# A recommendation tower on one core: field 26 of every second tile looked up on TensorE, a third chunk of sums on VectorE, two fields of one tile fetched by SyncE

## The chip, the core and the metric

The kernel runs on one NeuronCore of a Trainium2 chip. The core has five engines, each with its own instruction queue: TensorE (PE in the profile, its weight loads PEld), VectorE (DVE), ScalarE (ACT), GpSimd (POOL) and SyncE (SP, here only an issuer of DMAs). The metric is the device time of one execution in microseconds.

## What is computed

2048 samples each have 32 ids, one for each of 32 embedding tables of 16 floats a row. Fifteen tables are large (six of 12,500 rows, nine of 125,000), ten have 1250 rows and seven have 1000. The reference, cut to what matters:

```python
e = stack([tbl_f[ids[:, f]] for f in range(32)], axis=1)      # [2048, 32, 16]
z = sum(e[:, row, :] * e[:, col, :], axis=2)                  # all 496 pairs of fields
h = concatenate([z, dense_ctx], axis=1)                       # 496 + 16 = 512 columns
h = maximum(h @ W_top1 + b_top1, 0)                           # 512 -> 512
h = maximum(h @ W_top2 + b_top2, 0)                           # 512 -> 256
y = h @ W_top3                                                # 256 -> 1
```

All of it is fp32.

## The kernel before, in words

The samples are cut into 16 tiles of 128, one sample to a partition. A tile needs its 32 rows of 16 floats in `emb`; VectorE multiplies pairs of fields into `prod` (496 pairs of 16 floats); the 16 floats of each pair are added up; and the 512 columns of the result, turned so that they lie on partitions (`zT`, four chunks of 128), go through three layers on TensorE.

**Where the rows of `emb` come from.** The 17 small tables (17 fields) lie in SBUF. They are looked up by matmuls: `look_up` (L626 to L641) multiplies a one-hot matrix of ids with the table, cut into three bf16 parts, and a first matmul with `far_ten` or `far_eight` pushes the wrong candidates down, so that VectorE's maximum (`pick`, L456 to L466) leaves the right row. The fields are looked up in six rounds, `ROUNDS`; a round writes one of two banks and VectorE picks it. The rows of the 15 large fields are fetched by GpSimd with an indirect DMA for each field and tile (L363), 16 x 15 = 240 gathers, issued in the order of the tiles from the beginning. `GROUPS = [7, 5, 3]` are the large fields in the order in which VectorE multiplies them.

**How the 512 columns are summed.** The first three chunks of 128 pairs are added by TensorE: `sum_chunk` (L650 to L657) accumulates 16 transposing matmuls. The remaining 112 pairs are added by VectorE with `sum_pairs` (L508 to L512) in two reductions, of 22 and of 90 pairs, into `z_last`, and one transposing matmul turns them (`turn`, L659 to L664).

**The order of the work** is written out by hand: each engine has a function `window(t, ...)` that is called for each tile, twelve of the sixteen calls in a hardware loop over pairs of tiles. TensorE's window t (L694 to L725) does the third chunk of tile t-1 (`sum_chunk(t - 1, ..., 2, ...)`), turns its sums, runs the layers of tiles t-2 and t-1, looks up four rounds for tile t+1 and two for t+2, and does chunks 0 and 1 of tile t. VectorE's window t (L514 to L550) multiplies the pairs of tile t and picks the look-ups of tile t+1. ScalarE's window makes the one-hot matrices of tile t+2 (`distances`, `onehots`), copies `emb` into a bank that VectorE reads, and evicts the layers. SyncE (L284 to L333) loads the tables, weights and ids, and later one block of ids (`load_gids`) and one of dense columns (`load_dense`) for each tile. Semaphores join the queues; of those that matter here, `z_summed` is VectorE's last sum of a tile, `looked` a round of look-ups, `picked` its pick, `made` a step of products.

Of the kernel before, what the change touches and what calls it, by code (L numbers as in the profile page):

```python
# [5 lines left out]
P = 128  # L6
# [19 lines left out]
SMALL = [f for f in range(F) if VOCABS[f] == 1250] + [f for f in range(F) if VOCABS[f] == 1000]  # L26
LARGE = [f for f in range(F) if f not in SMALL]
FIELDS = SMALL + LARGE
S = len(SMALL)
TENS = sum(VOCABS[f] == 1250 for f in SMALL)  # L30
EIGHTS = S - TENS


ROWS = 125
CANDS = [VOCABS[f] // ROWS for f in SMALL]
# [8 lines left out]
PARTS = 3  # L44
SUB = 16
# [22 lines left out]
TURN_SUMS = 3  # L68
SUM_AT = TURN_SUMS * P
N_SUMS = N_PAIRS - SUM_AT  # L70

# [41 lines left out]
def dlrm_tower(nc, dense, ids, small_ids, ids_dram, tables, w1, b1, w2, b2, w3, out):  # L113
    with ExitStack() as ctx:
# [11 lines left out]
        ids_flat = sb("ids_flat", [P, S, SUB], I32)  # L126
        groups_int = sb("groups_int", [P, S, SUB], I32)
        groups_f16 = sb("groups_f16", [P, S, SUB], F16)
        gids = sb("gids", [P, 2, S * P], F16)
# [10 lines left out]
        field_int = sb("field_int", [P, TENS, SLOTS], I32)  # L140
        place_int = sb("place_int", [P, TENS * SLOTS], I32)
        same_field = sb("same_field", [P, TENS * SLOTS])
        same_place = sb("same_place", [P, TENS * SLOTS])
        others = sb("others", [P, TENS * SLOTS], BF16)
        far_ten = sb("far_ten", [P, TENS * D * SLOTS], BF16)
# [4 lines left out]
        mask = sb("mask", [P, TILES, S * SLOTS], BF16)  # L150
# [56 lines left out]
        onehot_made = sem("onehot_made")  # L207
        looked = sem("looked")
        picked = sem("picked")
        wrapped = sem("wrapped")  # L210
        landed = [[sem(f"landed{g}_{i}") for i in range(2)] for g in range(len(GROUPS))]
        last_landed = [sem(f"last_landed{i}") for i in range(len(LAST_PIECES))]
# [17 lines left out]
        scratch = ids_dram[0:1, :, :].rearrange("k f b -> (k f b)")  # L230
# [46 lines left out]

        block = ctx.enter_context(nc.Block())

        def load_tables(eng, r, skip=0, count=None):  # L280
            first, n = ROUNDS[r]
            for i in range(first + skip, first + (count or n)):
                rows = tables[SMALL[i]].rearrange("(p x) d -> p (x d)", x=CANDS[i])
                at = slice(CAND_AT[i] * D, CAND_AT[i + 1] * D)  # L284
                eng.dma_start(tab[0:EVEN, at], rows[0:EVEN, :]).then_inc(tab_loaded[r], 16)  # L285
                eng.dma_start(tab[EVEN:ROWS, at], rows[EVEN:ROWS, :]).then_inc(tab_loaded[r], 16)  # L286

        @block.sync
        def _(sp):
# [6 lines left out]

            def load_dense(t):
# [3 lines left out]
            sp.wait_ge(groups_steps, 4)  # L301
            sp.dma_start(scratch.rearrange("(p x) -> p x", p=P), groups_f16[:].rearrange("p f n -> p (f n)")
                         ).then_inc(groups_stored, 16)
            load_tables(sp, 2)
            load_tables(sp, 4, 0, 2)
# [11 lines left out]
            sp.dma_start(b2_sb[:], b2).then_inc(w_loaded, 16)  # L317
            sp.wait_ge(first_onehot, 1)
            load_gids(2)
            for t in range(2, TILES):  # L320
# [15 lines left out]
        def _(pool):  # L336
            nc.gpsimd.iota(row_int[:], pattern=[[1, 1]], base=0, channel_multiplier=1).then_inc(iotas_made, 1)
            nc.gpsimd.iota(cand_int[:], pattern=[[1, SLOTS]], base=0, channel_multiplier=0).then_inc(iotas_made, 1)
            nc.gpsimd.iota(field_int[:], pattern=[[1, TENS], [0, SLOTS]], base=0, channel_multiplier=0
                           ).then_inc(iotas_made, 1)  # L340
            nc.gpsimd.iota(place_int[:], pattern=[[1, TENS * SLOTS]], base=0, channel_multiplier=0
# [7 lines left out]
            for t in range(TILES):  # L349
                if t == 1:  # L350
                    pool.wait_ge(ids_loaded, 16)
                for g, n in enumerate(GROUPS):
                    if t >= 2:
                        pool.wait_ge(landed[g][t % 2], t // 2 * 16 * n)
# [14 lines left out]
        def _(dve):  # L369
# [25 lines left out]
            for far, fields, n in ((far_ten, TENS, SLOTS), (far_eight, EIGHTS, CANDS[TENS])):  # L395
# [6 lines left out]
            nc.vector.tensor_scalar(groups_int[:, 0:TENS, :], ids_flat[:, 0:TENS, :], 6554, None, ALU.mult  # L402
                                    ).then_inc(groups_steps, 1)
            nc.vector.tensor_scalar(groups_int[:, TENS:S, :], ids_flat[:, TENS:S, :], 3, None,
                                    ALU.logical_shift_right).then_inc(groups_steps, 1)
            dve.wait_ge(groups_steps, 2)
            nc.vector.tensor_scalar(groups_int[:, 0:TENS, :], groups_int[:, 0:TENS, :], 16, None,
                                    ALU.logical_shift_right).then_inc(groups_steps, 1)
            dve.wait_ge(groups_steps, 3)
            nc.vector.tensor_copy(groups_f16[:], groups_int[:]).then_inc(groups_steps, 1)  # L410

            def candidates(first, end, steps):
# [13 lines left out]
                for at0, fields, cand in ((0, SMALL[0:TENS], of_ten), (TENS, SMALL[TENS:S], of_eight)):  # L426
# [31 lines left out]
            def pick(t, r, look_bank=None):  # L458
# [7 lines left out]
                    AX.X, ALU.max).then_inc(picked, 1)  # L466

# [46 lines left out]
            def window(t, place, lands, before=1, look=True, last=False):  # L514
# [6 lines left out]
                dve.wait_ge(landed[0][place], lands * 16 * GROUPS[0])  # L521
                group_with_before(t, 0, 0, GROUPS[0]).then_inc(made, 1)
                if look:
                    pick(t + 1, 2)
                    pick(t + 1, 3)
                dve.wait_ge(e_copied, copies_done(t, 1))
                if before > 0:

                    dve.wait_ge(summed, chunks_done(t - 1, TURN_SUMS - 1))
# [4 lines left out]
                dve.wait_ge(landed[1][place], lands * 16 * GROUPS[1])  # L534
# [10 lines left out]
                sum_pairs(t, place, SUM_AT, PAIR_AT[5])  # L545
# [6 lines left out]
            def last_fields(t, place):  # L552
# [14 lines left out]
                sum_pairs(t, place, SUM_AT, PAIR_AT[5] + row2)  # L567
# [21 lines left out]
            with dve.Fori(0, (TILES - 4) // 2) as j:  # L589
                window(2 * j + 2, 0, j + 2, before=2)  # L590
                window(2 * j + 3, 1, j + 2, before=2)
            window(TILES - 2, 0, TILES // 2, before=2)
# [14 lines left out]
        def _(pe):  # L607
            n_masks = len(runs_of(SMALL[0:TENS])) + len(runs_of(SMALL[TENS:S]))
# [414 lines left out]
```

## Time and profile before

| | us |
|---|---|
| three runs, median (lowest to highest) | 598.27 (597.36 to 598.54) |
| the profiled execution, its own time | 597.35 |
| its span in the trace | 595.5 |
| busy: TensorE / VectorE / ScalarE / GpSimd | 284.9 / 250.7 / 146.4 / 236.1 |

The span is what the trace covers; the execution's own time has 1.85 us around it. Shares of busy time over the whole span hide that the kernel has two parts, one up to about 339 us and one behind it, in which the engines have quite different loads; the stretches have to be read one by one. An instruction's row in the timeline gives its start, its duration, its engine, line, operation and tiles, and in brackets how long the engine sat idle before it and what ended that.

### The profile page before, as it was taken

The numbers are of one execution on the slowest core, as the hardware profiler recorded it, in microseconds if no ns is written. First come the engines' busy times: TensorE is split into PE (matmuls) and PEld (weight loads), VectorE is DVE, ScalarE is ACT, GpSimd is POOL, SyncE is SP. The second block draws the span as 40 slices with busy tenths as digits, with TensorE's granted clock in tenths as the row PEclk, the third lists the DMA queues.
The fourth block names the chain that finished last, engine by engine and source line by source line (L and its number), as shares of the span: only waits on it lengthen the run. The fifth ranks groups of instructions, "written<-read, shape, count | busy, mean of one in ns | idle before, by whom it ended". The sixth has DMA issues, their size and how long they took to land.

```text
span 595.5 us, 7424 instructions
## 1 busy us (share of the span) xinstructions
PE 284.9 (48%) x2748; PEld 262.8 (44%) x2748; DVE 250.7 (42%) x326; ACT 146.4 (25%) x311; POOL 236.1 (40%) x250
## 2 busy tenths in 40 slices
PE   4210010010000002000301299999999999999998
PEld 1100000000000002000300289999999999999987
DVE  6100100000000004000100299988888889988973
ACT  5110100000000003000000165555445544555222
POOL 6777777777777777777770000000000000000000
PEclk9655555555555555555655599999999999999999
DMA  6600200000000000000000011111100111110000
GB/s 153 193 7 7 44 7 7 7 7 7 6 6 8 7 7 6 6 6 6 6 6 1 0 41 39 39 40 38 38 22 16 37 38 38 38 38 1 2 2 1
DMA packets 19036, 14.51 MB, mean 24 GB/s; under 512 B 9727, under 2 KB 16461, under 8 KB 19022
## 3 DMA queue, kind: packets, MB, share of 16 engines
q1 hardware_dynamic: 10284, 11.69, 6.5%
q0 software_dynamic: 7680, 1.98, 4.6%
q10 hardware_dynamic: 1058, 0.66, 0.4%
q8 instruction: 8, 0.13, 0.1%
q14 instruction: 6, 0.05, 0.0%
HBM read 14.24 MB, written 0.08 MB: 24 GB/s over the span
## 4 chain that ended last, share of the span: by engine, by line
PE 42%; another core or an unknown queue 38%; issue 13%; DVE 3%; SPq 1%; ACT 1%; DMA 1%; ACTq 0%; DVEq 0%
PE bank L656 15%; PE bank L676 9%; PE bank L638 8%; PE bank L685 5%; PE bank L635 3%; PE bank L692 1%; DVE emb L463 1%; DVE prod L473 1%; SPq L285 1%; PE bank L773 1%; DMA tab<-tbl 1%; SPq L286 1%; DVE mask L431 1%; PE bank L621 0%
## 5 line engine op out<-in xcount | busy, mean ns | idle before, releaser
L363 POOL DMA_INDIRECT emb<-tbl,idx x240 | 234.9, 979 | 75.2 <-issue 74.2
L463 DVE TENSOR_REDUCE emb<-bank 128x480 f32 (+5 forms) x96 | 55.1, 588 | 313.5 <-remote 264.3
L638 PE MATMUL bank<-parts,onehot 125*128 125x160 bf16 (+1 forms) x816 | 87.3, 235 | 84.2 <-issue 84.2
L635 PE MATMUL bank<-far_ten,named_ten 100*128 100x160 bf16 x160 | 38.9, 243 | 161.1 <-issue 128.5
L638 PEld LDWEIGHTS bank<-parts,onehot 125*128 125x128 bf16 x816 | 66.1, 101 | 91.6 <-issue 91.2
L656 PE MATMUL bank<-ident,prod 128*128 128x128 f32 x768 | 98.1, 282 | 0.0
L482 DVE TENSOR_TENSOR prod<-emb,bank 128x1904 f32<-128x1904 f32 (+5 forms) x51 | 94.1, 1849 | 0.0
L656 PEld LDWEIGHTS bank<-ident,prod 128*128 128x128 f32 x768 | 91.9, 196 | 0.0
L635 PEld LDWEIGHTS bank<-far_ten,named_ten 100*128 (+1 forms) x160 | 16.0, 100 | 167.9 <-issue 134.7
L676 PE MATMUL bank<-zT,w_sb 128*128 128x128 f32 x480 | 63.6, 276 | 1.3 <-ACT zT L875 1.3
L676 PEld LDWEIGHTS bank<-zT,w_sb 128*128 128x128 f32 x480 | 58.2, 192 | 1.8 <-ACT zT L875 1.8
L853 ACT COPY emb<-emb (+1 forms) x16 | 4.8, 299 | 174.6 <-issue 153.6
L635 PE MATMUL bank<-far_eight,named_eight 70*128 70x128 bf16 x112 | 25.6, 228 | 35.5 <-issue 35.5
L473 DVE TENSOR_TENSOR prod<-bank,emb 128x2176 f32<-128x2176 f32 x16 | 38.8, 2424 | 8.8 <-ACT bank L861 8.0
L881 ACT ACTIVATE h1T<-bank,b_sb 128x128 f32<-128x128 f32 x60 | 22.1, 368 | 73.2 <-PE bank L676 73.2
L847 ACT ACTIVATE onehot<-distance,one 125x1152 bf16<-125x1152 bf16 (+1 forms) x30 | 35.8, 1195 | 0.0
L510 DVE TENSOR_REDUCE z_last<-prod 128x22 f32<-128x352 f32 (+3 forms) x32 | 34.8, 1087 | 2.2
L837 ACT ACTIVATE distance<-gids,minus_row 125x1152 bf16<-125x1152 f16 (+1 forms) x30 | 34.4, 1194 | 0.1
L685 PE MATMUL bank<-h1T,w_sb 128*128 128x128 f32 x240 | 29.2, 275 | 0.0
L685 PEld LDWEIGHTS bank<-h1T,w_sb 128*128 128x128 f32 x240 | 28.0, 192 | 0.0
L635 PEld LDWEIGHTS bank<-far_eight,named_eight 70*128 (+1 forms) x112 | 11.1, 99 | 36.5 <-issue 36.5
L868 ACT COPY bank<-emb 128x112 f32 (+3 forms) x32 | 7.7, 242 | 67.6 <-issue 63.0
(71 smaller groups left out, 143.0 us busy)
## 6 DMA issues: line engine op xcount, KB each, us to landing
gids<-small_ids_f SPq DMA_DIRECT2D x16, 544.0 KB
emb<-tbl,idx POOLq DMA_INDIRECT x240
w_sb<-w SPq DMA_DIRECT2D x1, 1024.0 KB
w_sb<-w SPq DMA_DIRECT2D x1, 512.0 KB
tab<-tbl SPq DMA_DIRECT2D x7, 56.0 KB
tab<-tbl SPq DMA_DIRECT2D x5, 70.0 KB
tab<-tbl ACTq DMA_DIRECT2D x5, 70.0 KB
z_last<-dense SPq DMA_DIRECT2D x16, 8.0 KB
```

What stands on the lines that cost most here:

```text
L363: nc.gpsimd.indirect_dma_start(emb[:, t, at:at + D], None, tables[f], bass.IndirectOffsetOnAxis(ap=idx[:, t, f:f + 1], axis=0)).then_inc(d ...
L463: nc.vector.tensor_reduce(emb_at(t, SMALL_PLACE + first, n).rearrange("p a x -> p (a x)"), bank[:, from_bank, 0:width_of(r)].rearrange("p ...
L473: nc.vector.tensor_tensor(prod[:, 0:PAIR_AT[1] * D].rearrange("p (k x) -> p k x", k=SHIFTS), strided(bank[:, E_BANK, 0:S * D], [[0, SHIFTS ...
L482: return nc.vector.tensor_tensor(prod[:, at * D:(at + n * a) * D].rearrange("p (j i d) -> p j i d", j=n, d=D), strided(emb_at(t, PLACES[g] ...
L510: nc.vector.tensor_reduce(z_last[:, place, first - SUM_AT:end - SUM_AT], prod[:, first * D:end * D].rearrange("p (a d) -> p a d", d=D), AX ...
L635: nc.tensor.matmul(look, named[0:rows, bass.ts(t, P)], far[0:rows, field * w:(field + 1) * w], start=True, stop=False)
L638: mm = nc.tensor.matmul(look, onehot[:, place, i, :], parts[:, k, CAND_AT[i] * D:CAND_AT[i + 1] * D], start=False, stop=(k == PARTS - 1))
L656: mm = nc.tensor.matmul(bank[:, Z_BANK + place, c * P:(c + 1) * P], v[:, d, :], ident[:], start=(d == 0), stop=(d == D - 1), is_transpose= ...
L676: mm = nc.tensor.matmul(bank[:, H1_BANK + n % 2, 0:P], w1_sb[:, c, n * P:(n + 1) * P], zT[:, place, c, :], start=(c == 0), stop=(c == CHUN ...
L685: mm = nc.tensor.matmul(bank[:, H2_BANK, m * P:(m + 1) * P], w2_sb[:, c, m * P:(m + 1) * P], h1T[:, c, :], start=(c == 0), stop=(c == H1 / ...
L837: nc.scalar.activation(distance[:, first * P:(first + n) * P].rearrange("p (f j n) -> p f j n", f=n, n=SUB), gids[0:ROWS, place, :].rearra ...
L847: nc.scalar.activation(onehot[:, place, first:first + n, :].rearrange("p f b -> p (f b)"), distance[:, first * P:(first + n) * P], ACT.Rel ...
```

## The change

1. **Seven gathers go to TensorE.** For the tiles 3, 5, ... 15, field 26 (12,500 rows) is no longer gathered. Its table is kept in SBUF as ten slices of 1250 rows in fp32 (`table`, 800 KB, loaded by SyncE at the start). ScalarE makes one one-hot matrix for each slice in fp32 (`apart`, `onehot_slices`, two activations over 1280 columns for such a tile), TensorE adds one `far_ten` matmul and ten fp32 matmuls of 160 columns to round 3 of the look-ups, and VectorE picks them with a reduction of its own (`pick_sliced`). They stand in the windows of the even tiles 2, 4, ... 14.
2. **The third chunk goes from TensorE to VectorE.** `TURN_SUMS` is 2 instead of 3: the first of VectorE's two reductions has 150 pairs instead of 22, and TensorE turns two blocks of sums instead of one. For the last two tiles the third chunk stays on TensorE.
3. **Two gathers go to SyncE.** Fields 30 and 31 of tile 14 are fetched row by row: for each of 128 samples SyncE loads the two ids into registers and issues two DMAs of 64 bytes; 11 samples before tile 2, 9 after the loads of each tile from 2 to 14 (`fetch`).
4. The loads of ids for a tile are issued one place later in SyncE's order (`load_gids(t + 2)` behind `load_dense(t)`), and a block of slice ids (`load_sids`) is added for each second tile.

GpSimd is left with 231 gathers.

```diff
-TURN_SUMS = 3
+TURN_SUMS = 2
+FETCHES = [11] + [9] * (FETCHED_TILE - 1)
...
+            def fetch(k):
+                first = sum(FETCHES[:k])
+                for b in range(first, first + FETCHES[k]):
+                    _, rows = nc.values_load_multi_w_load_instructions(
+                        idx[b:b + 1, FETCHED_TILE, FETCHED[0]:FETCHED[0] + len(FETCHED)],
...
+                    for i, (f, row_of) in enumerate(zip(FETCHED, rows)):
+                        at = (PLACES[1] + i) * D
+                        sp.dma_start(emb[b:b + 1, FETCHED_TILE, at:at + D], tables[f][bass.ds(row_of, 1), :]
+                                     ).then_inc(fetched[i], 16)
...
             for t in range(2, TILES):
-                if t + 1 < TILES:
-                    sp.wait_ge(distance_made, stretches_done(t - 1, len(STRETCHES) - 1))
-                    load_gids(t + 1)
                 sp.wait_ge(summed, chunks_done(t - 2, CHUNKS - 1))
                 load_dense(t)
+                if t + 2 < TILES:
+                    sp.wait_ge(distance_made, stretches_done(t, len(STRETCHES) - 1))
+                    load_gids(t + 2)
+                    if t % 2 == FIRST_SLICED % 2:
+                        sp.wait_ge(slices_apart, sliced_before(t + 2))
+                        load_sids(t + 2)
+                if t <= FETCHED_TILE:
+                    fetch(t - 1)
...
                     for i in range(n):
                         f = FIELDS[GROUP_AT[g] + i]
+                        if f == SLICED and t >= FIRST_SLICED and t % 2 == FIRST_SLICED % 2:
+                            continue
+                        if t == FETCHED_TILE and f in FETCHED:
+                            continue
...
+            def pick_sliced(t):
+                at = SLICED_COL
+                nc.vector.tensor_reduce(
+                    emb_at(t, PLACES[0], 1).rearrange("p a x -> p (a x)"),
+                    bank[:, LOOK_BANK + SLICED_ROUND % 2, at:at + SLOTS * D].rearrange("p (x c) -> p x c", c=SLOTS),
+                    AX.X, ALU.max)
...
                     pick(t + 1, 2)
+                    if apart:
+                        dve.wait_ge(looked, rounds_done(t + 1, SLICED_ROUND))
+                        pick_sliced(t + 1)
                     pick(t + 1, 3)
...
-                sum_pairs(t, place, SUM_AT, PAIR_AT[5])
+                sum_pairs(t, place, SUM_AT + turned * P, PAIR_AT[5])
...
+                if apart and r == SLICED_ROUND:
+                    look = bank[:, to_bank, SLICED_COL:SLICED_COL + SLOTS * D]
+                    at = TEN_FIELDS.index(SLICED) * SLOTS * D
+                    nc.tensor.matmul(look, named_ten[0:ten_rows, bass.ts(t, P)],
+                                     far_ten[0:ten_rows, at:at + SLOTS * D], start=True, stop=False)
+                    for k in range(SLICES):
+                        mm = nc.tensor.matmul(look, sliced[:, k, :],
+                                              table[:, k, :].rearrange("p (c d) -> p d c", d=D),
+                                              start=False, stop=(k == SLICES - 1))
                 mm.then_inc(looked, 1)
...
-            def turn_sums(t, place, loads):
+            def turn_sums(t, place, loads, turned=False):
                 pe.wait_ge(z_summed, sums_done(t, SUMS - 1))
+                if not turned:
+                    turn(place, 2)
                 pe.wait_ge(dense_loaded[place], loads * 16)
                 turn(place, 3)
...
                 if before > 0:
-                    sum_chunk(t - 1, 1 - place, 2, GROUP1_STEP)
                     turn_sums(t - 1, 1 - place, loads)
```

How the order changes, at two places. First TensorE, the first instructions of its window in the loop (REGISTER_ALU and ISA rows set registers or carry a wait). Before:

```order
L656 MATMUL bank<-ident,prod 128x128 [waits made]
L656 MATMUL bank<-ident,prod 128x128 x15
L667 ISA
L668 ISA [waits z_summed]
L663 MATMUL bank<-ident,z_last 128x128 [waits dense_loaded0]
L682 REGISTER_ALU [waits y_copied]
L685 MATMUL bank<-h1T,w_sb 128x128 [waits h1_done]
```

and now:

```order
L772 MATMUL bank<-ident,z_last 128x128 [waits z_summed]
L779 ISA
L772 MATMUL bank<-ident,z_last 128x128 [waits dense_loaded1]
L793 ISA [waits y_copied]
L796 MATMUL bank<-h1T,w_sb 128x128 [waits h1_done]
```

The 16 matmuls of the third chunk are gone, and the window now begins with the wait for VectorE's last sum.

Second VectorE, in an even window, between the products of the first group and the first circle: the picks of rounds 2 and 3. Before:

```order
L463 TENSOR_REDUCE emb<-bank 128x32
L460 REGISTER_ALU
L463 ISA [waits looked]
L463 TENSOR_REDUCE emb<-bank 128x32
L526 REGISTER_ALU
L529 REGISTER_ALU [waits e_copied]
L530 ISA [waits summed]
L491 ISA [waits z_summed]
```

and now:

```order
L544 TENSOR_REDUCE emb<-bank 128x32
L615 REGISTER_ALU
L551 ISA [waits looked]
L551 TENSOR_REDUCE emb<-bank 128x16
L544 ISA [waits looked]
L544 TENSOR_REDUCE emb<-bank 128x32
L618 REGISTER_ALU
L623 ISA [waits e_copied]
L579 ISA [waits z_summed]
```

A reduction into 16 columns has come in between the two, behind a wait for the whole of round 3, and the wait for a summed chunk behind them is gone.

## Rows read from the trace of the kernel before

**Rows 1.** The page: its span, and GpSimd and TensorE's clock in 40 slices.

```profile
span 595.5 us, 7424 instructions
...
POOL 6777777777777777777770000000000000000000
PEclk9655555555555555555655599999999999999999
```

**Rows 2.** Timeline of GpSimd, two gathers near the start and the last two.

```profile
28.20 0.95 POOL L363 DMA_INDIRECT emb<-tbl,idx  x1 [0.30 <-issue]
29.45 0.95 POOL L363 DMA_INDIRECT emb<-tbl,idx  x1 [0.30 <-issue]
...
309.63 1.09 POOL L363 DMA_INDIRECT emb<-tbl,idx  x1 [0.30 <-issue]
311.03 1.09 POOL L363 DMA_INDIRECT emb<-tbl,idx  x1 [0.30 <-issue]
```

**Rows 3.** Timeline of TensorE where its slow part ends.

```profile
337.33 0.27 PE L635 MATMUL bank<-far_eight,named_eight 70*128 70x128 bf16 x1 [2.54 <-issue]
...
339.43 0.37 PE L638 MATMUL bank<-parts,onehot 125*128 125x128 bf16 x2 [0.43 <-issue]
```

**Rows 4.** Busy time by stretch: us, then each engine; clock, DMA share, GB/s last.

```profile
313.00:337.00 24.00, 2.23 (x9) 0.94 (x9) 2.97 (x3) 0.00 (x0) 0.00 (x0) 0.50 0.00 0
...
383.50:399.60 16.10, 16.10 (x172) 15.67 (x170) 14.50 (x17) 8.46 (x19) 0.00 (x0) 1.00 0.12 38
...
560.00:596.00 36.00, 31.79 (x290) 29.73 (x287) 21.48 (x29) 9.13 (x32) 0.00 (x0) 1.00 0.00 1
```

**Rows 5.** Timeline of one window around its start: VectorE, TensorE, a copy of ScalarE.

```profile
456.06 1.65 DVE L510 TENSOR_REDUCE z_last<-prod 128x90 f32<-128x1440 f32 x1
...
458.43 2.42 DVE L473 TENSOR_TENSOR prod<-bank,emb 128x2176 f32<-128x2176 f32 x1 [0.72 <-ACT bank L861]
...
459.80 0.27 PE L663 MATMUL bank<-ident,z_last 128*128 128x128 f32 x1
...
459.91 1.95 PE L685 MATMUL bank<-h1T,w_sb 128*128 128x128 f32 x16
460.27 0.56 ACT L875 COPY zT<-bank 128x512 f32<-128x512 f32 x1
460.77 1.21 DVE L463 TENSOR_REDUCE emb<-bank 128x480 f32 x2
...
461.90 2.13 DVE L482 TENSOR_TENSOR prod<-emb,bank 128x1904 f32<-128x1904 f32 x1
...
464.09 1.05 DVE L463 TENSOR_REDUCE emb<-bank 128x320 f32 x2
...
464.28 1.88 PEld L656 LDWEIGHTS bank<-ident,prod 128*128 128x128 f32 x16
```

**Rows 6.** VectorE by line and shape, 351 to 560 us: busy, mean ns, idle before.

```profile
L510 DVE TENSOR_REDUCE z_last<-prod 128x90 f32<-128x1440 f32 x13 | 21.5, 1653 | 0.4
L463 DVE TENSOR_REDUCE emb<-bank 128x320 f32 x24 | 11.8, 492 | 1.8 <-PE bank L638 0.2
...
L510 DVE TENSOR_REDUCE z_last<-prod 128x22 f32<-128x352 f32 x13 | 6.8, 520 | 1.6
```

**Rows 7.** The chain that ended last: start, us, what; x is passes.

```profile
351.86 1.84 PE bank L656 x16
353.70 0.89 PE bank L676 x8
```

**Rows 8.** Timeline of SyncE's DMA issues in one window and the first of the next.

```profile
460.11 0.33 SPq L298 DMA_DIRECT2D z_last<-dense  x1
460.48 0.44 SPq L294 DMA_DIRECT2D gids<-small_ids_f  x1
476.20 0.33 SPq L298 DMA_DIRECT2D z_last<-dense  x1
```

**Rows 9.** DMA issues: count, size, median us to landing.

```profile
idx<-ids ACTq DMA_DIRECT2D x1, 16.0 KB, 2.0
```

More of the change, by code:

```diff
@@ L44 @@
 PARTS = 3
+SLICES = VOCABS[SLICED] // (ROWS * SLOTS)
+SLICED_ROUND, SLICED_COL = 3, 320
+FIRST_SLICED = 3
 SUB = 16
@@ L512, in sum_pairs, with window @@
                                         AX.X, ALU.add).then_inc(z_summed, 1)
-            def window(t, place, lands, before=1, look=True, last=False):
+            def window(t, place, lands, before=1, look=True, apart=False, turned=False, fetch=False, last=False):
                 small_products(t, before > 0)
@@ L533, in window @@
                     return
-                dve.wait_ge(landed[1][place], lands * 16 * GROUPS[1])
+                if fetch:
+                    dve.wait_ge(landed[1][place], 16 * (lands * GROUPS[1] - len(FETCHED)))
+                    for field in fetched:
+                        dve.wait_ge(field, 16 * P)
+                else:
+                    dve.wait_ge(landed[1][place], lands * 16 * GROUPS[1])
                 group_with_before(t, 1, 0, GROUPS[1]).then_inc(made, 1)
@@ L631, in look_up @@
                     w = CANDS[i] * D
-                    named, far, field, rows = ((named_ten, far_ten, i, TENS * SLOTS) if i < TENS else
+                    named, far, field, rows = ((named_ten, far_ten, i, ten_rows) if i < TENS else
                                                (named_eight, far_eight, i - TENS, EIGHTS * SLOTS))
@@ L648, in look_up_rounds @@
                     pe.wait_ge(picked, rounds_done(t, r) - 2)
-                    look_up(t, place, r)
+                    if apart is not None and r == SLICED_ROUND:
+                        pe.wait_ge(slices_made, apart + 1)
+                    look_up(t, place, r, apart=apart is not None)
             def sum_chunk(t, place, c, step):
@@ L694, in layer3, with window @@
                 mm.then_inc(y_ready, 1)
-            def window(t, place, loads, before=2, look=True, ahead=True):
+            def window(t, place, loads, before=2, look=True, ahead=True, apart=None):
                 if before > 0:
-                    sum_chunk(t - 1, 1 - place, 2, GROUP1_STEP)
                     turn_sums(t - 1, 1 - place, loads)
@@ L892, in copy_y, with window @@
                 nc.scalar.copy(y[0:1, bass.ts(t, P)], bank[0:1, H2_BANK, Y_COL:Y_COL + P]).then_inc(y_copied, 1)
-            def window(t, place, loads, before=2, look=True, ahead=True):
+            def window(t, place, loads, before=2, look=True, ahead=True, slices=None):
                 if ahead:
@@ L908, in window @@
                 copy_group(t, 0, GROUP0_STEP)
+                if slices is not None:
+                    apart(t + 2, slices)
                 if before == 0:
@@ L916, in window @@
                     copy_named(2)
+                if slices is not None:
+                    onehot_slices(slices)
                 copy_group(t, 1, GROUP1_STEP)
```

145 lines of the change are left out of this document (101 added, 44 removed).

## The prediction

> **What bounds the kernel now.** I read the page first [rows 1]: GpSimd is busy in the first 21 of 40 slices and not afterwards, and TensorE's granted clock stands at 0.5 up to two slices later (1.2 GHz of 2.4) and at full afterwards. So there are two kernels in one, and I read them apart.
>
> The first is the stretch of the gathers. GpSimd issues one every 1.25 us at the start and every 1.40 us at the end, the last at 311.03 [rows 2]. In this stretch no engine is busy: between 313 and 337 us TensorE executed 9 matmuls, with a clock of 0.50, and VectorE three instructions [rows 4]. TensorE's matmuls are 0.27 us long and preceded by 2.54 us in which nothing released them [rows 3]; they come one by one until about 339 us, 26 us after the last gather. What ends this stretch is therefore the number of gathers: 240 x 1.40 = 336 us, and it ends where that product says, not where GpSimd is done issuing.
>
> The second is the steady part. In one window of it (16.10 us) TensorE is busy 16.10, VectorE 14.50, ScalarE 8.46, at a full clock [rows 4]. TensorE is the bound; VectorE has 1.6 us of slack. The VectorE groups repeat 13 times in 209 us [rows 6], one window each 16.09 us. Windows 1 to 14 lie in this part, then some 32 us of end.
>
> **The change part by part.**
>
> *Nine gathers fewer.* Nine times 1.40 us, if the stretch goes on ending with the gathers: -12.6. Bounds: 9 x 1.25 = 11.3, by the spacing at the start [rows 2], and 0, if something else holds the stretch. I take -12.6, as the end of the stretch matches the later spacing. TensorE executes some nine matmuls fewer inside the stretch and does them behind it: +0.5.
>
> *The longer sum of VectorE.* The first reduction grows from 22 to 150 pairs, so from 352 to 2400 elements. Two sizes stand in [rows 6]: 1653 ns for 1440, 520 ns for 352, that is 1.041 ns an element; 2400 give 2.65 us, **+2.13** a window. It stands in windows 0 to 13. VectorE's slack was 1.6, so it becomes the bound: 14.50 + 2.13 + 0.1 of gaps between instructions = **16.73** a window against 16.09. Of its idle time now, 0.72 us stand ahead of the first product, behind ScalarE's copy [rows 5], which follows TensorE's look-ups; the rest is of the same kind. With TensorE no longer the bound I let all of it go. Bounds: it goes, 0; it stays, +1.6 less the 0.1.
>
> *The third chunk off TensorE.* 16 passes, 1.84 us [rows 7], go; one more turn comes, 0.12 as the ones of 0.1 to 0.15 that are spaced so in [rows 5]. On TensorE this frees 1.72 us in every window; since VectorE is now the bound, it buys nothing by itself. In the order of TensorE the turn of the sums is now first: what used to be done while VectorE's last sum was still running now waits behind it.
>
> *The slices on TensorE.* Ten fp32 matmuls of 160 columns and one `far_ten`. The nearest row is layer 1: 8 passes, 0.89 us, for four fp32 matmuls of 128 columns [rows 7], so 0.224 each and 0.28 for 160 columns: **2.8 + 0.07**. Their moving side is read with a stride of 16 floats (`p (c d) -> p d c`). Rows bound this from both sides: the chunk sums also read a strided operand, as weights, and pay 0.115 a pass against 0.111 [rows 7], nearly nothing; no row shows a strided moving side, and the upper end is a pass that takes twice as long: 5.6. Lower end: 160 columns cost no more than 128, 2.24. I take 2.8.
>
> *Where the slices stand.* They are in round 3, and VectorE waits for this round in the middle of its window, between the products of the first group and the first circle. Both engines start from the same event, VectorE's last sum. VectorE then does the small products (2.42), two picks, the 1904 products and the pick of round 2: from 458.43 to 464.09 + 0.49 is **6.15 us** [rows 5, 6]. TensorE turns two blocks (0.24), then does layer 2, a piece of layer 1, layer 3 and rounds 2 and 3; from 459.91 to 464.28 this took 4.37 [rows 5]; then 2.87 of slices: 7.48. The signal goes over twice, to TensorE and back; a hand-over of that kind is 0.20 in [rows 5] (turn done at 460.07, ScalarE's copy at 460.27) and for the way back I take 0.3, an estimate from the same row: **8.0 us**. So VectorE waits 8.0 - 6.15 = 1.85 in each even window, and nothing stands behind it in its queue that could go ahead. The pick itself has 160 elements: 492 ns for 320 [rows 6], less 160 at the sums' 1.04 ns, give 0.33; I take 0.25, as picks in a row overlap a little (the two of 480 end to end in 1.21 with the next row 1.13 behind their start [rows 5]). An even window: 16.73 + 0.25 + 1.9 = **18.9**.
>
> *The other edits.* ScalarE gets two activations over 1280 columns, some 2.8 us (by its copy of 512 columns in 0.56 [rows 5]); it is busy 8.46 of 16.1 [rows 4], and they stand behind work that VectorE reads late, so 0; without that cover they would delay the copy of the first group by that much in the even windows. The 800 KB table is loaded inside the stretch, where all transfers have 300 us: 0. The ids of a tile are asked for a window earlier than TensorE needs them: 0.
>
> *SyncE's rows.* Each row is one load of two ids and two DMA issues. SyncE's issues take 0.33 to 0.44, and one follows the other after 0.37 us, without waiting until the first has landed; from 460.92 to 476.20 SyncE has nothing to do [rows 8]. That is 15.3 us for nine rows now, and some 17 (a mean window of 17.8 less its other issues) in the longer windows, **1.87 us a row**. Two issues cost 0.8; the load of the ids is not in the trace. Below it costs 0, above as much as a whole small transfer, 2.0 [rows 9]: a row is 0.8 to 2.8. I take 1.65, as a load of 8 bytes inside the core is far less than a transfer from outside: 9 x 1.65 = 14.9, hidden. If a row costs more than 1.87, SyncE falls behind by 9 times the excess a window and all ids come late (a rival, below). By the Trainium skill, DMA: Bandwidth & Descriptors, section Latency and other measured facts, the floor of such a load is 600 ns; an estimate from that is 1.4 us a row, hidden as well; no row here shows it. The same page, Rules for kernel authors, speaks against this edit: many small transfers should be made into one, as one under 64 KB is mostly overhead, and its section on the anatomy of a DMA puts that overhead at about 2 us each. Were it paid by SyncE, 18 issues would be 36 us a window and the kernel some 240 us slower; the issues 0.37 us apart [rows 8] say that the issuer doesn't pay it.
>
> *The sum.* -12.6 + 0.5 (stretch), +2.1 (tile 0's longer sum, behind the stretch), 7 odd windows x (16.73 - 16.09) = +4.5, 7 even windows x (18.9 - 16.09) = +19.7 (window 14 keeps its third chunk on TensorE and has the slices there, which are about as much), +1 at the end, where the third chunk of tile 14 stays but its order moves. Together **+15.2**. The profiled execution had a span of 595.5 [rows 1] and took 597.35; that becomes 612.6. It stood 0.9 below the median, 598.27, so for the median I say **614**.
>
> **The rivals.** A measurement of this kernel can tell some 0.2 per cent, 1.2 us, from no change.
> - *SyncE is late.* If a row costs 2.1 us, nine take 18.9 us and SyncE's window with its other issues 19.9, against a mean of 17.8: 13 x 2.1 = 27 us more, about 641; below 1.87 us nothing changes. For it: the load isn't in the trace. Chance 0.15.
> - *The strided slices cost double,* 5.6 us: 7 x 2.8 = 20 more, 634. For it: no row has a strided moving side; against it: the strided weights cost nothing [rows 7]. Chance 0.12.
> - *VectorE takes its longer sum for nothing: faster.* If the longer sum costs no more than the 1.6 us of slack, or the idle time in front of TensorE is what makes it late, TensorE with 1.72 less in odd windows and 1.15 more in even ones sets the pace, and the order lets round 3 come early enough. Then 14 windows change by -0.6 to +0.3, and the -12.6 stays: 582 to 590. It is decided by the sum's cost: 1.5 us or less instead of 2.13, and by a round 3 that is ready 6.15 us behind the sum. Against it: the two sizes in [rows 6] leave little room, and 4.37 + 2.87 is longer than 6.15 by the rows alone. Chance 0.10.
> - *The stretch does not shorten,* because what runs to 339 us isn't the gathers: +27.8 in place of +15.2, about 627. Against it: 240 x 1.40. Chance 0.05.
> - The clock could fall, as TensorE is only 88 per cent busy then; but between 560 and 596 it was busy 31.79 of 36 at 1.00 [rows 4]. I give this nothing by itself.
>
> **How the numbers follow.** My forecast (VectorE is the bound, and waits for the sliced round) has 0.58. Its own range: slices at 2.24, -4; the idle times staying, up to +10; the stretch at 11.3, +1.3: 607 to 626. The range over all reaches down towards the fast rival and up to the doubled slices and a slightly late SyncE: **599 to 636**. Faster 0.10, within 0.2 per cent 0.05, slower 0.85.
>
> **What would show it.** Right: the gathers number 231 and TensorE's slow part ends at 325 to 328; VectorE's first sum takes 2.6 to 2.7 us; odd windows of 16.7, even ones of 18.9, where VectorE's longest idle time stands ahead of the pick of 160 elements and is ended by TensorE's sliced matmuls, 10 of them in some 2.8 us; SyncE idle at the end of each window. Wrong: windows of 16 us or less, a slow part that ends where it did, ScalarE or VectorE waiting for ids or fetched rows, slices of 0.5 us each.

## The result, and the profile after

The changed kernel takes 637.56 us (median of 8 runs, 636.51 to 638.29) against 597.57 before: ratio 1.0665, with a 95% interval of 1.0653 to 1.0676. It is slower, as forecast, by 40 us where 15 were expected; the time lies 1.6 us above the upper end of the range. The profiled execution took 637.76, with a span of 636.0 against 595.5 [rows 1].

The page after the change: its span, GpSimd and TensorE's clock in 40 slices.

```profile
span 636.0 us, 8222 instructions
...
POOL 6777777777777777776000000000000000000000
PEclk9655555555555555556567999998989998999999
```

Two things differ from [rows 1]. The stretch with a clock of 0.5 is shorter, and behind it the clock isn't at full everywhere: three slices of 8 tenths stand among the nines, where before there was none below 9 once it had risen.

Timeline of TensorE where its slow part ends, after the change; [rows 3] answer to it.

```profile
325.50 0.27 PE L736 MATMUL bank<-parts,onehot 125*128 125x128 bf16 x1 [1.11 <-issue]
326.90 0.27 PE L736 MATMUL bank<-parts,onehot 125*128 125x128 bf16 x1 [1.13 <-issue]
326.96 0.31 PE L733 MATMUL bank<-far_eight,named_eight 70*128 70x128 bf16 x1
```

From 326.96 on no idle time stands ahead of a matmul any more. Before, that was at 339.43 to 339.49, so the slow part is 12.5 us shorter.

Now the steady part, cut at the start of VectorE's second sum (L598 with 1440 elements, L510 before), which stands at the end of each tile's window; window 1 begins at that of tile 0. Before, the stretches are 16.08 to 16.11 us from window 5 on and all at a clock of 1.00 ([rows 4] hold one window). The first is shorter, and TensorE isn't busy throughout in it:

```profile
345.95:359.97 14.02, 12.96 (x139) 12.48 (x137) 13.95 (x16) 7.41 (x14) 0.00 (x0) 1.00 0.13 42
```

After the change, with the columns of [rows 4]:

```profile
375.10:391.85 16.75, 14.61 (x154) 13.97 (x154) 16.32 (x16) 10.89 (x21) 0.00 (x0) 1.00 0.11 35
391.85:413.72 21.87, 20.07 (x175) 18.15 (x175) 16.58 (x18) 8.68 (x19) 0.00 (x0) 1.00 0.12 41
413.72:430.47 16.75, 14.61 (x154) 13.97 (x154) 16.32 (x17) 10.89 (x21) 0.00 (x0) 1.00 0.12 34
430.47:453.96 23.49, 21.70 (x175) 19.77 (x175) 16.66 (x17) 8.56 (x19) 0.00 (x0) 0.93 0.12 38
...
532.83:550.85 18.02, 16.25 (x154) 15.62 (x154) 16.44 (x16) 10.88 (x21) 0.00 (x0) 0.91 0.10 31
```

Windows of odd tiles take 16.75 us, as forecast (16.73), and VectorE is busy 16.32 of them. Windows of even tiles take 21.87 instead of 18.9. And two even windows of 23.5 and one odd window of 18.02 have a mean clock of 0.93 and 0.91.

The groups of TensorE's sliced matmuls (345 to 590 us) and of two reductions of VectorE (360 to 580 us), with the columns of [rows 6]:

```profile
L745 PE MATMUL bank<-table,sliced 125*128 125x160 f32 x120 | 33.6, 448 | 0.0
```

```profile
L598 DVE TENSOR_REDUCE z_last<-prod 128x150 f32<-128x2400 f32 x11 | 29.2, 2653 | 1.4
...
L551 DVE TENSOR_REDUCE emb<-bank 128x160 f32 x6 | 2.0, 325 | 30.1 <-PE bank L745 30.1
```

Six sliced rounds are 120 passes and 33.6 us: 5.6 us a round and 0.28 a pass. VectorE stood idle for 30.1 us ahead of the six picks of a slice, 5.0 each, and TensorE's sliced matmuls ended it. The long sum takes 2.653 us.

How one of these waits looks: VectorE's timeline of an even window at full clock.

```profile
510.97 1.65 DVE L598 TENSOR_REDUCE z_last<-prod 128x90 f32<-128x1440 f32 x1
512.53 2.42 DVE L561 TENSOR_TENSOR prod<-bank,emb 128x2176 f32<-128x2176 f32 x1
...
518.04 0.48 DVE L544 TENSOR_REDUCE emb<-bank 128x320 f32 x1
523.24 0.33 DVE L551 TENSOR_REDUCE emb<-bank 128x160 f32 x1 [4.71 <-PE bank L745]
```

From the end of the sum (512.62) to the pick is 10.6 us; VectorE was ready after 5.9. The idle 0.72 us ahead of the products of 2176 elements [rows 5] is gone.

Now the falls of the clock. TensorE's timeline at the start of an even window, and the same place in stretches of 1 us (columns of [rows 4]):

```profile
472.42 0.44 PE L772 MATMUL bank<-ident,z_last 128*128 128x128 f32 x2 [2.14 <-DVE z_last L598]
472.70 2.85 PE L796 MATMUL bank<-h1T,w_sb 128*128 128x128 f32 x16
```

```profile
472.00:473.00 1.00, 0.58 (x5) 0.58 (x6) 1.00 (x2) 1.00 (x2) 0.00 (x0) 1.00 0.00 0
473.00:474.00 1.00, 1.00 (x10) 1.00 (x9) 1.00 (x1) 0.81 (x2) 0.00 (x0) 0.81 0.03 3
474.00:475.00 1.00, 1.00 (x7) 1.00 (x6) 1.00 (x2) 0.00 (x0) 0.00 (x0) 0.50 0.58 184
475.00:476.00 1.00, 1.00 (x7) 1.00 (x7) 1.00 (x3) 0.42 (x2) 0.00 (x0) 0.50 0.94 287
476.00:477.00 1.00, 1.00 (x6) 0.95 (x5) 1.00 (x1) 0.21 (x1) 0.00 (x0) 0.50 0.94 365
477.00:478.00 1.00, 1.00 (x11) 0.59 (x10) 0.87 (x1) 0.75 (x2) 0.00 (x0) 0.98 0.17 62
```

TensorE had been idle for 2.14 us, waiting for VectorE's last sum; after it had begun to work again the granted clock fell from 1.00 to 0.50 (2.4 to 1.2 GHz), and the 16 passes of layer 2 took 2.85 us instead of the 1.95 in [rows 5]; in the stretch from 477 on it is back. Not each such wait is followed by a fall: other windows begin with waits of 1.79 and 2.15 us and stay at 1.00. The DMA traffic in the last two columns comes behind the fall (a share of 0.03 in the stretch in which it begins); the even window from 391.85 has it too, with a share of 0.77 to 0.84 between 396 and 399, and stays at 1.00.

SyncE's rows in one window, issued and ended:

```profile
456.56 0.42 SPq L331 DMA_DIRECT2D gids<-small_ids_f  x1
457.86 13.58 SPq L378 DMA_DIRECT2D emb<-tbl  x18
472.89 0.37 SPq L339 DMA_DIRECT2D z_last<-dense  x1
```

The last of these nine rows by itself:

```profile
470.77 0.67 SPq L378 DMA_DIRECT2D emb<-tbl  x2
```

It begins 12.91 us behind the first, which is 1.61 a row, with the load of the ids. From the first issue to the last the nine rows take 13.58 us, which leaves out the first row's load; in other windows it is up to 14.26.

**The sum in measured terms.** Up to the second sum of tile 0 the change saves 10.06 us (345.95 before, 335.89 after: 12.5 less, and the longer sum and the matmuls that were left over). From there to the same sum of tile 14 it costs 50.50 (222.57 before, 273.07 after). The end behind is equal within 0.1. That is +40.5.

### The profile page after: what moved, and what is told of

Its sections match the earlier page's. It is cut to its first block, busy times and chain, and to the rows that moved or that the text cites. A ratio compares the mean times of both kernels' runs of the same rounds, so it can differ in the third digit from the quotient of the medians.

```text
span 636.0 us, 8222 instructions
## 1 busy us (share of the span) xinstructions
PE 308.3 (48%) x2685; PEld 275.6 (43%) x2685; DVE 280.5 (44%) x334; ACT 165.2 (26%) x325; POOL 227.1 (36%) x241
## 4 chain that ended last, share of the span: by engine, by line
another core or an unknown queue 27%; issue 27%; PE 25%; DVE 15%; ACT 4%; DVEq 1%; SPq 1%; DMA 0%; ACTq 0%
PE bank L745 6%; DVE prod L570 5%; PE bank L765 4%; PE bank L787 4%; PE bank L796 3%; PE bank L736 3%; DVE z_last L598 3%; DVE prod L561 2%; DVE emb L544 2%; PE bank L733 1%; PE bank L803 1%; DVE prod L579 1%; PE bank L884 1%; PE bank L772 1%
## 5 line engine op out<-in xcount | busy, mean ns | idle before, releaser
L439 POOL DMA_INDIRECT emb<-tbl,idx x231 | 225.9, 978 | 72.4 <-issue 71.4
L733 PE MATMUL bank<-far_ten,named_ten 110*128 110x160 bf16 x160 | 39.7, 248 | 161.6 <-issue 129.3
L733 PEld LDWEIGHTS bank<-far_ten,named_ten 110*128 (+1 forms) x160 | 16.4, 102 | 166.4 <-issue 132.4
L765 PE MATMUL bank<-ident,prod 128*128 128x128 f32 x544 | 69.4, 282 | 0.0
L765 PEld LDWEIGHTS bank<-ident,prod 128*128 128x128 f32 x544 | 66.1, 196 | 1.0
L598 DVE TENSOR_REDUCE z_last<-prod 128x90 f32<-128x1440 f32 (+4 forms) x32 | 64.6, 2020 | 2.2
L745 PE MATMUL bank<-table,sliced 125*128 125x160 f32 x140 | 39.2, 448 | 0.0
L796 PE MATMUL bank<-h1T,w_sb 128*128 128x128 f32 x240 | 33.6, 300 | 0.0
L745 PEld LDWEIGHTS bank<-table,sliced 125*128 125x128 f32 x140 | 28.1, 205 | 8.0
L796 PEld LDWEIGHTS bank<-h1T,w_sb 128*128 128x128 f32 x240 | 31.5, 212 | 0.1
```

The costliest lines, as they stand in the source:

```text
L439: nc.gpsimd.indirect_dma_start(emb[:, t, at:at + D], None, tables[f], bass.IndirectOffsetOnAxis(ap=idx[:, t, f:f + 1], axis=0)).then_inc(d ...
L598: nc.vector.tensor_reduce(z_last[:, place, first - SUM_AT:end - SUM_AT], prod[:, first * D:end * D].rearrange("p (a d) -> p a d", d=D), AX ...
L733: nc.tensor.matmul(look, named[0:rows, bass.ts(t, P)], far[0:rows, field * w:(field + 1) * w], start=True, stop=False)
L745: mm = nc.tensor.matmul(look, sliced[:, k, :], table[:, k, :].rearrange("p (c d) -> p d c", d=D), start=False, stop=(k == SLICES - 1))
L765: mm = nc.tensor.matmul(bank[:, Z_BANK + place, c * P:(c + 1) * P], v[:, d, :], ident[:], start=(d == 0), stop=(d == D - 1), is_transpose= ...
L796: mm = nc.tensor.matmul(bank[:, H2_BANK, m * P:(m + 1) * P], w2_sb[:, c, m * P:(m + 1) * P], h1T[:, c, :], start=(c == 0), stop=(c == H1 / ...
```

## The experiments

The questions were: why do the slices take 5.6 us; is anything else late behind that wait; what is the clock's share and what causes it; and what do the parts of the change do apart.

**Is it the stride?** ScalarE turns the table once, in the stretch of the gathers.

```diff
+            act.wait_ge(table_loaded, 32)
+            nc.scalar.copy(table_d[:].rearrange("p s (d c) -> p s d c", c=SLOTS),
+                           table[:].rearrange("p s (c d) -> p s d c", d=D)).then_inc(table_turned, 1)
...
-                                              table[:, k, :].rearrange("p (c d) -> p d c", d=D),
+                                              table_d[:, k, :],
```

> The changed kernel with one edit: ScalarE turns the table once, in the stretch of the gathers, so that the moving side of the sliced matmuls lies contiguous; the sums and the order stay. Theory (the read with a stride of 16 floats makes a pass of the slices take twice its time): a pass takes 0.14 us in place of 0.28, the ten slices 2.8 in place of 5.6, VectorE's wait ahead of the pick of 160 falls from 4.7 to 1.9, even windows from 21.9 to 19.0, and the time to 612 to 618 us, 20 to 25 below the changed kernel. Rival (160 columns of fp32, or the load of 125 x 128 fp32 weights, cost that by themselves): passes stay at 0.28 and the time at 636 to 639. On the clock: if the falls to 0.50 follow TensorE's idle time at the window's start, one or more stay; if they belong to the long slices, none.

Measured: 622.69 us, ratio 1.0423 (1.0406 to 1.0440). The group of the sliced matmuls, and two windows:

```profile
L747 PE MATMUL bank<-table_d,sliced 125*128 125x160 f32 x140 | 20.4, 301 | 0.0
```

```profile
352.01:371.20 19.19, 17.49 (x177) 16.76 (x175) 16.58 (x17) 8.52 (x19) 0.00 (x0) 1.00 0.15 48
...
387.95:408.72 20.77, 18.99 (x175) 18.36 (x175) 16.67 (x17) 8.56 (x19) 0.00 (x0) 0.92 0.18 43
```

Seven rounds take 20.4 us, 2.9 each: the stride doubled them, not the 160 columns and not the fp32 weights. The even window at full clock is 19.19. The time is above the expected 612 to 618, because each of the six other even windows has a fall of the clock (1.6 us each).

**At which stride?** The same read at 2, 4 and 8 floats:

```diff
-table[:, k, :].rearrange("p (c d) -> p d c", d=D),
+table[:, k, :].rearrange("p (x h) -> p h x", h=2),
```

and h=4, h=8.

> The changed kernel with the slices read at a stride of 2 floats in place of 16: first the 80 even columns, then the 80 odd ones. It changes which numbers meet in a pick, so field 26 of the odd tiles differs. If any stride makes the pass slow, it stays at 0.28 us and the time at 636 to 640; if only a long one does, the pass is 0.14 and the time 614 to 624, as with the turned table.

> The changed kernel with the slices read at a stride of 4 floats (four runs of 40 columns); as with the stride of 2, other numbers meet in a pick, so field 26 of the odd tiles differs. At a stride of 2 floats the slices took 3.1 us, at 16 floats 5.6. If what costs is that no two accesses in a row fall into the same 16 bytes, a stride of 4 floats is already as slow: 5.6 us, time 634 to 640. If the price grows with the distance, the slices lie between: 3.5 to 5 us, 624 to 634. If only the 64 bytes are too long, 2.9 to 3.1 us and 614 to 625.

> The same with a stride of 8 floats (eight runs of 20 columns); field 26 of the odd tiles differs. With the 16 bytes as the price: 5.6 us and 634 to 640, as with 4 and with 16. With a price that grows: more than at 4. With 64 bytes as the limit: 2.9 to 3.1 us.

Measured, in one run each: 624.32, 640.09 and 641.29 us. The sliced group of the three kernels, in this order:

```profile
L745 PE MATMUL bank<-table,sliced 125*128 125x160 f32 x140 | 21.4, 305 | 0.0
```

```profile
L745 PE MATMUL bank<-table,sliced 125*128 125x160 f32 x140 | 41.0, 462 | 0.0
```

```profile
L745 PE MATMUL bank<-table,sliced 125*128 125x160 f32 x140 | 41.7, 467 | 0.0
```

That is 3.06, 5.86 and 5.96 us a round, against 2.9 contiguous and 5.6 at 16 floats; the times at 4 and 8 floats lie at and just above the upper end expected. The price is a step, not a slope: at 2 floats two elements in a row share 16 bytes and it isn't paid; from 4 floats on, with one element in 16 bytes, it is. By the Trainium skill, Advanced Engine Details and Errata, section Memory Cachelines, SBUF has lines of 16 bytes, and at least two hits on a line are needed to absorb its latency. The runs agree with that for TensorE's moving side: the step lies between 8 and 16 bytes. They don't show it for the weights: the chunk sums read `prod` with a stride of 16 floats as weights, at 0.115 a pass [rows 7].

**Is anything late behind the wait?** Leave out the ten matmuls (and so field 26 of the odd tiles from 3 on):

```diff
-                    for k in range(SLICES):
-                        mm = nc.tensor.matmul(look, sliced[:, k, :],
...
```

> The changed kernel without the ten sliced matmuls; their far_ten matmul, the one-hot matrices, the pick and SyncE's rows stay. Field 26 of the odd tiles from 3 on is left out of the output. Theory (all that was missed lies in the wait for the sliced round and in what the clock takes): VectorE is then the bound alone, odd windows 16.75, even ones 17.0, time 598 to 602. Rival (SyncE's rows or ScalarE's slices are late too, hidden behind the wait): even windows of 18 or more, 606 or more.

Measured: 601.20 us, ratio 1.0061 (1.0044 to 1.0077). Three of its windows:

```profile
387.68:404.16 16.48, 14.68 (x155) 14.05 (x155) 16.31 (x18) 8.67 (x19) 0.00 (x0) 1.00 0.16 55
404.16:420.90 16.74, 14.60 (x154) 13.97 (x154) 16.31 (x16) 10.88 (x21) 0.00 (x0) 1.00 0.10 34
420.90:438.97 18.07, 16.27 (x155) 15.64 (x155) 16.67 (x17) 8.57 (x19) 0.00 (x0) 0.91 0.17 50
```

Even windows take 16.48 us at full clock, odd ones 16.75; three take 18.07 to 18.15 at a clock of 0.91. So in the even windows neither SyncE's rows nor ScalarE's slices were hidden behind the wait, and the pick costs nothing that shows (17.0 was expected). Without these matmuls and with all else the change is still 3.9 us slower than the kernel before, measured beside it (597.26).

**Who should sum the third chunk?** Back on TensorE for every tile, with the slices as in the change and with the turned table:

```diff
-                sum_pairs(t, place, SUM_AT + turned * P, PAIR_AT[5])
+                sum_pairs(t, place, SUM_AT + (turned or (True, True)[place]) * P, PAIR_AT[5])
...
-                    turn_sums(t - 1, 1 - place, loads)
+                    of_pe = (True, True)[1 - place]
+                    if of_pe:
+                        sum_chunk(t - 1, 1 - place, 2, GROUP1_STEP)
+                    turn_sums(t - 1, 1 - place, loads, turned=of_pe)
```

> The changed kernel with the third chunk of every tile back on TensorE, VectorE's first sum back at 22 pairs; slices as in the change (strided), fetches kept: 231 gathers. Theory (TensorE's load decides with slices of 5.6): odd windows 16.1, even ones 16.1 + 5.7 = 21.8, time 597.6 - 12.1 + 7 x 5.7 = 625, 12 below the changed kernel, so moving the chunk costs 12. Rival (the wait for the sliced round decides whoever does the chunk): even windows stay at 21.9 or grow, as the chunk's 1.84 stands ahead of the slices: 23 to 24, time 633 to 640.

> Both edits: the table turned once by ScalarE, and the third chunk back on TensorE. Theory: slices of 2.8, TensorE is the bound throughout at a full clock, even windows 16.1 + 2.9 = 19.0, odd ones 16.1: 597.6 - 12.1 + 7 x 2.9 = 606. If the turned table gains nothing: 625 as without it.

Measured: 623.13 us, ratio 1.0436 (1.0418 to 1.0453), and 604.41 us, ratio 1.0118 (1.0101 to 1.0135). Two windows of each:

```profile
422.23:443.80 21.57, 21.57 (x194) 19.84 (x192) 14.62 (x17) 8.43 (x18) 0.00 (x0) 1.00 0.15 42
443.80:459.88 16.08, 16.08 (x172) 15.65 (x171) 14.40 (x17) 10.78 (x20) 0.00 (x0) 1.00 0.12 35
```

```profile
417.14:436.04 18.90, 18.90 (x194) 18.47 (x192) 14.62 (x17) 8.43 (x18) 0.00 (x0) 1.00 0.12 48
436.04:452.12 16.08, 16.08 (x172) 15.65 (x171) 14.40 (x16) 10.78 (x20) 0.00 (x0) 1.00 0.12 35
```

TensorE is busy all through these windows, and the clock never falls. The window is the sum of TensorE's work, 16.08 plus the slices. Moving the chunk to VectorE, meant to make room on TensorE, costs 14 to 18 us (637.56 less 623.13, 622.69 less 604.41), since TensorE then waits for VectorE at the start of each window and VectorE for the slices in its middle. With the turned table, half of the 18 is the clock: 9.1, as the runs with a filled wait below show.

**The chunk move alone, and the fetch alone.** No slices; 240 and 238 gathers. SyncE's order of the id loads (part 4 of the change) stays as it is in the change, here and in the run with nine gathers left out.

```diff
-            window(1, 1, 2, before=1, slices=0)
+            window(1, 1, 2, before=1)
...
-                        if f == SLICED and t >= FIRST_SLICED and t % 2 == FIRST_SLICED % 2:
-                            continue
```

and the same for the other slice steps; for the first also without `fetch`, for the second with the chunk on TensorE.

> Of the change only the second part: the third chunk on VectorE, 240 gathers, no slices, no fetches. Theory of the load: VectorE is the bound, windows of 16.5 to 16.75 instead of 16.09: 13 x 0.4 to 0.65 + 2.1 (tile 0) = 7 to 11 more, 604 to 608. On the clock: if the falls follow TensorE's wait for VectorE's last sum, they come here too, some in the 13 windows, 1.3 to 1.6 us each, and the time is up to 610 to 618; if they belong to the slices, the clock stays at 1.00 behind the stretch and the time at 604 to 608.

> Of the change only the third part: SyncE fetches two fields of tile 14 row by row; field 26 is gathered for every tile again and the third chunk stays on TensorE: 238 gathers. Theory (each gather fewer ends the slow stretch 1.40 us earlier, and SyncE's rows, 15.3 us a window in the changed kernel's trace, fit in 16.09): TensorE's windows stay at 16.09 and the time falls by 2 x 1.40 = 2.8 to 594.5, ratio 0.9953. Rival (SyncE's rows delay ids or fetched fields, or its DMAs slow TensorE): windows over 16.2, time 597 or more.

Measured: the chunk move alone 608.10 us, ratio 1.0177 (1.0161 to 1.0192). Three of its windows:

```profile
397.92:415.96 18.04, 16.25 (x154) 15.62 (x154) 16.44 (x16) 8.55 (x19) 0.00 (x0) 0.91 0.10 31
415.96:432.35 16.39, 14.61 (x154) 13.97 (x154) 16.23 (x17) 8.60 (x19) 0.00 (x0) 1.00 0.11 34
432.35:450.39 18.04, 16.25 (x154) 15.62 (x154) 16.44 (x17) 8.56 (x19) 0.00 (x0) 0.91 0.10 31
```

VectorE is the bound at 16.4 a window, and the falls are there without a slice in the kernel.

The fetch alone takes 594.88 us, ratio 0.9952 (0.9939 to 0.9966). TensorE's windows stay at 16.08 to 16.12, and SyncE is done 0.35 us before its next issue (its rows take 14.04 us here, not the 15.3 that the expectation names):

```profile
459.10 14.04 SPq L374 DMA_DIRECT2D emb<-tbl  x18
473.49 0.37 SPq L337 DMA_DIRECT2D z_last<-dense  x1
```

It is the one of the three parts that pays, by 2.7 us, and the fastest version with the whole computation. The slices were not run without the fetch; with it, and the third chunk on TensorE, they took 623.13 and 604.41 us above, 28 and 9.5 more than the fetch alone. SyncE has no room left for a third field in such windows.

**What is a gather worth?** Nine are left out of the kernel before and their places filled with zeros.

> The kernel before (third chunk on TensorE, no slices, no fetches) with the nine gathers left out and their places filled with zeros by VectorE at the start: the values of field 26 in the odd tiles from 3 on, and of fields 30 and 31 in tile 14, are left out. Theory (the stretch is 1.40 us a gather): TensorE's slow part ends 12.6 earlier, time 584.7 + 0.5, ratio 0.979. Rival (something else holds the stretch): less than 6 us are saved.

Measured: 585.27 us, ratio 0.9793 (0.9778 to 0.9808), 12.35 us less than the kernel before, measured beside it, 1.37 a gather. The gain that the change aims at exists in full. What holds TensorE back in the 26 us behind the last gather, no run here shows.

**Does the wait make the clock fall?** Seven matmuls that nobody reads, ahead of TensorE's wait for the last sum; with the turned table, and with the chunk move alone.

```diff
                 if before > 0:
+                    for _ in range(7):
+                        nc.tensor.matmul(bank[:, Z_BANK + place, :], ident_bf[:], far_ten[:, 0:512], start=True, stop=True)
                     turn_sums(t - 1, 1 - place, loads)
```

> The kernel with the turned table and, ahead of TensorE's wait for VectorE's last sum, seven bf16 matmuls of 512 columns (some 1.5 us) into a bank that is free then; nothing reads them. Theory (the granted clock falls because TensorE is idle some 1.6 to 2.15 us there): no falls behind the stretch, even windows 19.2 in all, 6 x 1.6 + 1 to 2 less than with the turned table alone: 610 to 613. Rival (the falls come from the slices or from the load as a whole): falls stay in most even windows, 620 to 624.

> The chunk move alone with the same seven matmuls ahead of the wait. Theory (idle time): the two windows of 18.0 become 16.4 and the first one 16.4 to 17, the clock stays at 1.00: 608.1 - 2 x 1.65 - 0.5 to 1 = 604. Rival: unchanged at 608, or longer if the filling delays the turn.

Measured: 613.57 us, ratio 1.0266 (1.0249 to 1.0283), and 603.88 us, ratio 1.0104 (1.0087 to 1.0121); 9.1 and 4.2 less than without the filling. Two windows of the first:

```profile
387.99:407.18 19.19, 18.55 (x182) 17.22 (x181) 16.58 (x17) 8.67 (x19) 0.00 (x0) 1.00 0.16 47
407.18:423.93 16.75, 16.47 (x164) 14.77 (x163) 16.32 (x16) 10.89 (x21) 0.00 (x0) 1.00 0.10 34
```

All its windows of the steady part are at 1.00. In the filled chunk move one window falls, the first; two waits, of 1.05 and 0.87 us, follow each other there. More work on TensorE made the kernel faster, which only the clock explains. So the falls belong to TensorE's idle time at the window's start.

The length of the wait counts as well. In the changed kernel and the six others above with the chunk on VectorE and an unfilled wait, the waits ahead of the first turn of windows 2 to 14 are as follows (a fall: a mean clock under 1.00 in the 4 us behind the wait):

| wait | windows | followed by a fall |
|---|---|---|
| 1.58 to 1.61 us | 7 | 0 |
| 1.78 to 1.92 us | 55 | 9 |
| 2.12 to 2.15 us | 29 | 20 |

The longest all stand ahead of even windows, so the length and the place are not told apart. Why one wait of 2.15 us is followed by a fall and the next isn't stays open.

## Why the prediction was wrong, step by step

*The stretch of the gathers* was right in size: 12.5 us shorter against 12.6, and 12.35 in time for nine gathers left out.

*The longer sum and the odd windows* were right in size: 2.653 us for the sum against 2.65, 16.75 a window against 16.73. But the second number is right by two errors that cancel: VectorE alone needs 16.40 (the chunk move alone), so my sum was 0.33 too high; and ScalarE's slices, which I had put at nothing, give most of it back: in the odd windows they delay the copies of the second group, by 0.28 us. The timeline of one such window has it:

```profile
464.12 1.35 ACT L975 ACTIVATE sliced<-sliced,one 125x1280 f32<-125x1280 f32 x1
...
465.53 0.21 ACT L996 COPY emb<-emb  x1
...
465.88 0.33 DVE L579 TENSOR_TENSOR prod<-bank,emb 128x160 f32<-128x160 f32 x1 [0.28 <-ACT emb L996]
```

*The place of the slices* was right as a mechanism: VectorE waits in the middle of each even window for the sliced round, and both paths start at VectorE's last sum. With slices of 2.9 us and the wait filled, the pick starts 7.9 us behind the sum against 8.0, VectorE waits 2.03 us against 1.85, and the even window takes 19.19 against the 18.9 that I gave it.

*The price of the slices* is the step that failed: "I take 2.8". They cost 5.6 us, the upper end that I had kept as a rival with a chance of 0.12. The error was the nearest row: I took the strided weights of the chunk sums [rows 7] as a sign for a strided moving side, and the runs show that the two sides differ. In the sum it is 21.87 - 19.19 = 2.68 us in each of 7 even windows, **18.8 us**.

*The clock* is the second: "I give this nothing by itself". I argued from a busy share of 88 per cent at full clock in the end of the trace [rows 4]. The share of a whole window doesn't tell where the clock falls: with the turned table, odd windows with 14.61 us of work in 16.75 stay at 1.00, and six of the seven even ones fall, with more work for their length (18.99 in 20.77). The falls follow some 2 us of idle time close together, which the change itself puts at each window's start, because TensorE's first work is now the turn of the sums; in the end that I argued from, no idle time is longer than 0.71. The prediction had noticed this wait and asked only what it delays. In the profiled run the falls cost 0.8 in window 1, 2 x 1.62 in even windows and 1.27 in an odd one: **5.3 us**.

The turned table with TensorE's wait filled behaves as the kernel that the prediction described, and it takes 613.57 us against the predicted 614. That they lie so close is in part luck: by its windows' rows, window 1 costs 2.45 us and not the 0.64 of an odd window (16.47 against 14.02, where I had 16.09), and window 14 costs 0.91 and not 2.8 (16.81 against 15.90). Between the same sums of tile 0 and tile 14 it needs 248.91 us, the changed kernel 273.07: the difference of 24.2 is the 18.8 and the 5.3. The sign and the order of the terms stood; two costs at one place each were set too low, and both in the same direction, so that even the doubled slices (634 in the rivals) fell short. Two sums of the prediction don't come out, with no weight for the result: by its own terms its forecast's range begins at 610, not 607, and the rival of the stretch gives 626, not 627.

*SyncE's rows* cost 1.61 us against 1.65 taken, and are hidden. The estimate of 1.4 from the Trainium skill, DMA: Bandwidth & Descriptors (section Latency and other measured facts) is 0.2 too low. The overhead of about 2 us that I took from the Trainium skill, DMA: Bandwidth & Descriptors (its section on the anatomy of a DMA) is that of a DMA issued by GpSimd, a condition that I left out. SyncE doesn't pay such a cost as an issuer: 18 issues in 13.58 us.

*The rivals.* The one for the faster side failed where the text said it would be decided: the sum took 2.65 and round 3 came late. A late SyncE did not occur.

## What to carry to other kernels

Price a strided operand by the side on which it is read: rows of strided weights say nothing of a strided moving side, and one copy by an idle engine ahead of the loop was worth 15 us here. When work leaves the engine that is the bound, look at what that engine now waits for: the time saved on TensorE became an idle time in one piece, and that cost the clock as well. A kernel with two such parts gains from the shorter first part only if the second keeps its bound full: a gather is worth 1.4 us, and putting seven of them on TensorE costs 2.8 us each with contiguous slices, so only the two that went to an idle queue paid.

## What the runs showed of the hardware

- An fp32 matmul of 160 moving columns (two passes) takes 0.146 us a pass contiguous, 0.153 at a stride of 2 floats, and 0.293, 0.298 and 0.280 at 4, 8 and 16 floats.
- Behind a wait of TensorE of 1.78 to 2.15 us once a window the granted clock fell to 0.50 in part of the windows: two of 13 with the chunk move alone, six of the seven even ones with the turned table. Each fall cost 1.3 to 1.65 us. With seven unread matmuls, which shortened the wait by 1.5 us, no window behind the first fell.
- SyncE issues a register-addressed DMA of 64 bytes every 0.81 us with the load of its address counted in, in the steady part; in the stretch of the gathers 22 such issues took 102.2 us.
